# Scores, values and desk pieces of two steps as one block, and maxima over pairs of 512 columns

## The diff under test

Per chunk, the maxima of four query tiles were 16 pairs of 400 or 402 columns. They become 12 pairs of 512 columns, and one last unit with the 66 columns that are left of each of the four tiles. Each step now has one such unit. TensorE places it ahead of the scores in odd steps of a chunk and behind them in even steps; the values of two steps and at most one or two desk pieces follow in even steps (a piece at i + 0.5 stands behind the values). A chunk's maxima start three steps ahead of its predecessor's end, not two. ScalarE and VectorE take the pieces in the new order. The weights of a head pair are loaded earlier, and two tensors lie elsewhere in SBUF, with which the turning of the feed-forward weights (W pieces of the last window) starts earlier.

```diff
-HALF = 400
-MPIECES = [(0, HALF), (HALF, HALF), (2 * HALF, HALF + 2), (TE - HALF - 2, HALF + 2)]
-UNITS = (TOK // CHUNKS) * len(MPIECES)
+WIDE = TE // CHUNK
+REST = TE - WIDE * CHUNK
+UNITS = (TOK // CHUNKS) * WIDE + 1
...
-TURNED_AT = [39, 43, 45, 46, 47, 49, 50, 51]
+TURNED_AT = [26.5, 30.5, 36.5, 38.5, 39.5, 43.5, 49.5, 51.5]
...
-WITHIN_M = {2: "Q1", 5: "V0", 8: "V1", 11: "V2", 14: "V3"}
+WITHIN_M = {2: "Q1", 4: "V0", 6: "V1", 8: "V2", 10: "V3"}
 PROLOGUE = BEFORE_M + [WITHIN_M[n] for n in sorted(WITHIN_M)] + ["T0"]
-D_AT, OA_AT, OB_AT, T_AT, PREP_AT = 1, 5, 9, 11, (4, 8, 12)
+D_AT, OA_AT, OB_AT, T_AT, PREP_AT = 2.5, 6.5, 8.5, 10, (0.5, 10.5, 12.5)
...
-UNITS_AT = [1, 1, 1, 1, 2, 1, 2, 1, 2, 1, 1, 1, 1]
-UNITS_LAST_AT = [1, 1, 1, 1, 2, 1, 2, 1, 2, 1, 1, 1, 1]
-LEAD = 2
-VALUES_AT = {0: (-3, -2, -1), 2: (0, 1), 4: (2, 3), 6: (4, 5), 8: (6, 7), 10: (8, 9)}
+UNITS_AT = [1] * TT
+LEAD = 3
+VALUES_AT = {0: (-2, -1), 2: (0, 1), 4: (2, 3), 6: (4, 5), 8: (6, 7), 10: (8, 9), 12: (10,)}
 EARLY = sum(UNITS_AT[-LEAD:])
-NORMALISE_AT = {2: 0, 3: 1}
+NORMALISE_AT = {3: 0, 4: 1}
...
+def pieces_at(i, first=False, last=False):
+
+    order = desk_order(first, last)
+    return [order[at] for at in (i, i + 0.5) if at in order]
 
 
...
+            if b == 0:
+                xnT = sb("xnT", [P, KT, S])
+                ctxT = sb("ctxT", [P, KT, TE])
         ctx_nat = [v_pair[b][:, :, :] for b in range(2)]
-        xnT = sb("xnT", [P, KT, S])
-        ctxT = sb("ctxT", [P, KT, TE])
...
-        mx = sb("mx", [P, 2, TOK // CHUNKS, len(MPIECES)])
+        mx = sb("mx", [P, 2, TOK // CHUNKS, WIDE + 1])
...
                 for c in range(1, CHUNKS):
                     send_shift(p, c)
+                    if more and c in (1, 3):
+                        k = {1: "k", 3: "q"}[c]
+                        sp.wait_ge(desk_full, desk_before(p, k.upper() + "3") + 1)
+                        load(k, p + 2)
                 if not last:
                     send_shift(p, 0)
+                if more:
+                    sp.wait_ge(desk_full, desk_before(p, "V3") + 1)
+                    load("v", p + 2)
 
...
             def window(p, b, first=False, last=False):
                 for i in range(STEPS):
                     exp(p, i)
-                    name = desk_order(first, last).get(i)
-                    if name:
-                        desk_piece(p, name, 1 - b)
                     if i and i % TT == 0:
                         copy_o(p, i // TT - 1)
+                    for name in pieces_at(i, first, last):
+                        desk_piece(p, name, 1 - b)
...
             def unit_max(g, n, deep):
 
                 pair = mring[(g * UNITS + n) % 3] if deep else mb
-                j, u = n // len(MPIECES), n % len(MPIECES)
+                j, u = n // WIDE, n % WIDE
                 if n == 0 and not (isinstance(g, int) and g == 0):
                     dve.wait_ge(nm_ready, g)
                 dve.wait_ge(max_full, g * UNITS + (n + 1))
-                nc.vector.tensor_reduce(mx[:, :, j, u], pair[:, :].rearrange("p (h k) -> p h k", h=2)[:, :, 0:MPIECES[u][1]],
-                                        AX.X, ALU.max).then_inc(max_free, 1)
+                heads = pair[:, :].rearrange("p (h k) -> p h k", h=2)
+                if n < UNITS - 1:
+                    nc.vector.tensor_reduce(mx[:, :, j, u], heads, AX.X, ALU.max).then_inc(max_free, 1)
+                else:
+                    rest = heads[:, :, 0:TOK // CHUNKS * REST].rearrange("p h (j k) -> p h j k", k=REST)
+                    nc.vector.tensor_reduce(mx[:, :, :, WIDE], rest, AX.X, ALU.max).then_inc(max_free, 1)
...
                     for n in units[1:]:
                         unit_max(p * CHUNKS + chunk, n, False)
-                    name = desk_order(first, last).get(i)
-                    if name:
+                    for name in pieces_at(i, first, last):
                         desk_piece(p, name, 1 - b)
...
-                k0, w = MPIECES[u]
-                for h in range(2):
-                    own = slice(h * D, (h + 1) * D)
-                    last = mm(pair[:, h * CHUNK:h * CHUNK + w], q_hi[b][own, j * P:(j + 1) * P],
-                              k_hi[b][own, k0:k0 + w])
+                if n < UNITS - 1:
+                    parts = [(0, c * 4 + n // WIDE, n % WIDE * CHUNK, CHUNK)]
+                else:
+                    parts = [(REST * j, c * 4 + j, WIDE * CHUNK, REST) for j in range(TOK // CHUNKS)]
+                for at, j, k0, w in parts:
+                    for h in range(2):
+                        own = slice(h * D, (h + 1) * D)
+                        last = mm(pair[:, h * CHUNK + at:h * CHUNK + at + w], q_hi[b][own, j * P:(j + 1) * P],
+                                  k_hi[b][own, k0:k0 + w])
                 last.then_inc(max_full, 1)
 
...
                     ub = b if chunk < CHUNKS else 1 - b
 
+                    before, after = (units, []) if i % TT % 2 else ([], units)
+                    for n in before:
+                        unit_scores(*ahead, n, ub, False)
                     scores(p, i, b)
-                    for n in units[:1]:
+                    for n in after:
                         unit_scores(*ahead, n, ub, False)
-                    name = desk_order(first, last).get(i)
-                    if name:
-                        desk_piece(p, name, 1 - b)
+                    order = desk_order(first, last)
+                    if i in order:
+                        desk_piece(p, order[i], 1 - b)
                     if i:
                         for t in VALUES_AT.get(i % TT, ()):
                             values(p, i - i % TT + t, b)
-                    for n in units[1:]:
-                        unit_scores(*ahead, n, ub, False)
+                    if i + 0.5 in order:
+                        desk_piece(p, order[i + 0.5], 1 - b)
                 for t in VALUES_AT[0]:
                     values(p, STEPS + t, b)
 
```

More of the change, by code:

```diff
@@ L119, in units_at @@
     c, t = i // TT, i % TT
-    table = UNITS_LAST_AT if last else UNITS_AT
+    table = UNITS_AT
     if t < TT - LEAD:
@@ L132, in ug_made @@
     return 2 * (it + 1) - sum(1 for t in DVE_UP if t <= it)
-assert sum(UNITS_AT) == sum(UNITS_LAST_AT) == UNITS and sum(UNITS_LAST_AT[-LEAD:]) == EARLY
+assert sum(UNITS_AT) == UNITS
 def gated_block(nc, x, ctx, g_xattn, g_ffn, wq, wk, wv, wo, w_gate, w_up, w_down, out):
@@ L370, in send_shift, with window @@
                                  nmT[4 * h:4 * h + 4, :].bitcast(F32)).then_inc(shift_in, 16)
[L372 to L381, removed]
+            def window(p, b, first=False, last=False, more=True):
+                if first:
+                    sp.wait_ge(desk_full, desk_before(p, "Q3+") + 1)
                     load("q", p + 1)
-                else:
+                if last:
                     sp.wait_ge(pv_done, p * STEPS)
@@ L404, in _ @@
             sp.dma_start(w_o[:, :], wo_v[0]).then_inc(wo_in, 16)
+            sp.wait_ge(desk_full, desk_before(-1, "K3") + 1)
+            load("k", 1)
+            sp.wait_ge(desk_full, desk_before(-1, "V3") + 1)
+            load("v", 1)
             sp.wait_ge(zeroed, 2)
@@ L407, in _ @@
             window(0, 0, first=True)
-            with sp.Fori(0, PAIRS // 2 - 1) as n:
+            with sp.Fori(0, PAIRS // 2 - 2) as n:
                 window(1 + 2 * n, 1)
                 window(2 + 2 * n, 0)
-            window(PAIRS - 1, 1, last=True)
+            window(PAIRS - 3, 1)
+            window(PAIRS - 2, 0, more=False)
+            window(PAIRS - 1, 1, last=True, more=False)
             sp.wait_ge(desk_full, desk_before(PAIRS, "Ob3'") + 1)
@@ L1010, in unit_scores @@
                 pair = mring[(c * UNITS + n) % 3] if deep else mb
-                j, u = c * 4 + n // len(MPIECES), n % len(MPIECES)
                 if n == 0:
```

## The program it belongs to

```python
# x (1, 2048, 256), ctx (1, 1601, 256); H = 16 heads of D = 64
Q = einsum('bsm,hmd->bhsd', layernorm(x), Wq)
K = einsum('bsm,hmd->bhsd', ctx, Wk)
V = einsum('bsm,hmd->bhsd', ctx, Wv)
A = softmax(Q @ K^T / 8, axis=-1)
x = x + tanh(g_xattn[0]) * (concat_heads(A @ V) @ Wo)
x = x + tanh(g_ffn[0]) * ffn(layernorm(x))      # quantised, not touched
```

## Baseline

| | |
|---|---|
| time, median of 3 runs (lowest to highest) | 1550.43 us (1549.19 to 1553.89) |
| profiled execution: time, span | 1551.16 us, 1549.4 us |
| TensorE matmuls busy | 1406.3 us (91%) |
| GpSimd, VectorE, ScalarE busy | 953.3 us (62%), 861.7 us (56%), 592.3 us (38%) |
| mean granted TensorE clock | 0.964 of full speed |
| VectorE's reductions of maxima, 128x2 from 128x800 | 500, of 995 ns in the mean |
| TensorE idle ahead of the matmuls into `mb` | 32.4 us, 29.3 of them for that reduction |

### Its profile

The page is one execution under the profiler, slowest core; times in us unless marked ns, Lnnn a source line. Parts: engine busy times, 40 slices in busy tenths (PEclk is TensorE's granted clock), DMA queues, the critical chain, the costliest instruction groups (busy, mean ns, idle before and its releaser), DMA issues.

```text
span 1549.4 us, 21260 instructions
## 1 busy us (share of the span) xinstructions
PE 1406.3 (91%) x7728; PEld 736.2 (48%) x7728; DVE 861.7 (56%) x1079; ACT 592.3 (38%) x681; POOL 953.3 (62%) x412
## 2 busy tenths in 40 slices
PE   6899999999999999999999999999999989789228
PEld 4444544445444544454445444544454444367127
DVE  6555445554555455545554555455555885567981
ACT  2343333433333333333333333333333333336640
POOL 0376677767676767667767676677767777511340
PEclk9999999999999999999999999999999999879659
DMA  4000000000000000000000000000001000000001
GB/s 111 11 1 1 1 11 5 1 1 11 5 1 1 9 8 1 1 2 14 1 1 1 12 5 1 1 11 4 1 1 42 5 1 1 21 1 0 0 0 55
DMA packets 24438, 13.95 MB, mean 9 GB/s; under 512 B 13962, under 2 KB 24076, under 8 KB 24332
## 3 DMA queue, kind: packets, MB, share of 16 engines
q1 hardware_dynamic: 24332, 12.53, 3.0%
HBM read 10.29 MB, written 2.10 MB: 8 GB/s over the span
## 4 chain that ended last, share of the span: by engine, by line
PE 75%; DVE 17%; issue 5%; POOL 2%; ACT 1%; DMA 1%; DVEq 0%; SPq 0%; ACTq 0%; POOLq 0%
PE ob L933 25%; PE scores L933 22%; PE desk L933 17%; PE mb L933 9%; DVE mx L692 8%; DVE lanes L813 2%; DVE o_sb L733 1%; DVE q_lo L660 1%; DVE gate L887 1%; PE scores L950 1%; DVE k_lo L660 1%; DVE w_nat L753 0%; DVE up L863 0%; POOL gate L478 0%; DVE st L639 0%
## 5 line engine op out<-in xcount | busy, mean ns | idle before, releaser
L452 POOL TENSOR_TENSOR psum_p<-psum_p,ring 128x1024 f32<-128x1024 f32 (+1 forms) x352 | 835.7, 2374 | 243.0 <-ACT ring L550 222.5
L692 DVE TENSOR_REDUCE mx<-mb 128x2 f32<-128x800 f32 x500 | 497.3, 995 | 540.6 <-PE mb L933 540.1
L550 ACT ACTIVATE ring<-scores 128x1024 f32<-128x1024 f32 (+1 forms) x416 | 425.8, 1024 | 614.6 <-PE scores L933 611.4
L933 PE MATMUL ob<-ring,v_pair 128*64 128x512 f32 (+1 forms) x1664 | 400.5, 605 | 0.0
L933 PE MATMUL mb<-k_hi,q_hi 64*128 64x400 f32 x1000 | 203.1, 402 | 32.4 <-DVE mx L692 29.3
L933 PE MATMUL scores<-q_hi,k_hi 64*128 64x512 f32 (+1 forms) x832 | 189.1, 451 | 10.3 <-DMA shift<-nmT 5.3
L933 PEld LDWEIGHTS ob<-ring,v_pair 128*64 128x64 f32 (+1 forms) x1664 | 102.6, 136 | 197.4 <-issue 192.1
L448 POOL TENSOR_TENSOR psum_p<-ring 128x1024 f32<-128x1024 f32 x32 | 77.2, 2413 | 182.1 <-PE desk L933 121.5
L933 PEld LDWEIGHTS mb<-k_hi,q_hi 64*128 64x128 f32 x1000 | 93.7, 184 | 200.6 <-DVE mx L692 143.7
L933 PE MATMUL scores<-q_hi,k_lo 64*128 64x512 f32 (+1 forms) x832 | 165.2, 393 | 0.0
L933 PE MATMUL scores<-shift,ones_r 64*128 64x512 f32 (+1 forms) x832 | 164.9, 392 | 0.0
(11 more groups left out here) (152 smaller groups left out, 1033.1 us busy)
## 6 DMA issues: line engine op xcount, KB each, us to landing
xacc<-in_x SPq DMA_DIRECT2D x4, 512.0 KB, 6.6
out<-xacc SPq DMA_DIRECT2D x4, 512.0 KB, 3.0
v_pair<-in_ctx SPq DMA_DIRECT2D x2, 768.0 KB
w_k<-in_L_xattn_Wk SPq DMA_DIRECT2D x16, 64.0 KB, 1.9
w_q<-in_L_xattn_Wq SPq DMA_DIRECT2D x16, 64.0 KB, 2.1
w_v<-in_L_xattn_Wv SPq DMA_DIRECT2D x16, 64.0 KB, 2.0
w_o<-in_L_xattn_Wo SPq DMA_DIRECT2D x8, 128.0 KB, 2.5
shift<-nmT SPq DMA_DIRECT2D x64, 2.0 KB
```

The costliest lines, as they stand in the source:

```text
L452: nc.gpsimd.tensor_tensor(acc, acc, ring[0:rows, i % RING, :], ALU.add)\
L550: nc.scalar.activation(ring[0:rows, i % RING, :], sc[i % 2][0:rows, :], ACT.Exp, scale=SCALE)\
L692: nc.vector.tensor_reduce(mx[:, :, j, u], pair[:, :].rearrange("p (h k) -> p h k", h=2)[:, :, 0:MPIECES[u][1]], AX.X, ALU.max).then_inc(ma ...
L933: return nc.tensor.matmul(out_, lhsT, rhs, start=start, stop=stop)
```

## Forecast, written ahead of the run

TensorE was taken to bound the kernel in attention; -2.6 - 0.85 + 0.85 + 0.5 + 0.2 = -1.9 us a chunk, 61 us over 32 chunks, 52 taken: 1498 us, range 1480 to 1528.

## On the chip

The kernel now needs 4.2% less time.

| | before | after |
|---|---|---|
| time, median (lowest to highest) | 1549.81 us (1548.16 to 1553.89) | 1485.96 us (1484.29 to 1486.45) |
| ratio to before, 95% interval | | 0.9582 (0.9562 to 0.9603) |
| profiled execution: time, span | 1551.16 us, 1549.4 us | 1484.29 us, 1482.5 us |
| TensorE, VectorE, ScalarE, GpSimd busy | 1406.3, 861.7, 592.3, 953.3 us | 1354.0, 841.6, 578.3, 954.6 us |
| mean granted TensorE clock | 0.964 | 0.963 |

A forecast was written before the change was run, and what follows sets the result against it.

The forecast's parts named there:

- Waits of the pairs: In attention, pairs of maxima waiting for VectorE to empty their one buffer: removing these waits and restarts saves 2.2 us a chunk.
- Desk pieces that wait: In attention on TensorE, desk pieces that wait between the streams: the change saves 0.4 us a chunk.
- Trips between scores: TensorE leaving the row-split scores and returning: eleven trips a chunk become seven, saving 0.85 us a chunk.
- The reduction of 1024 elements: VectorE's reduction of a wide pair of maxima: estimated at 1.23 us, from 995 ns for 800 elements.
- Late pairs behind Q and K pieces: VectorE does the low part first, so a block's second pair comes about 0.6 us late, five a head pair: 0.85 us a chunk.
- The normalisation delays one more pair: In each chunk, the normalisation makes one more pair of maxima late, adding 0.5 us.
- Short pairs: Four short pairs of maxima a chunk cost about 0.2 us more than the columns saved.
- waits not seen: Some waits the prediction did not see would remain, so of the 61 us summed only 52 were taken.
- The strongest counter-case: VectorE late for nearly every pair, 13 waits of 0.44 us a chunk: about 1620 us; slower was given 0.06.

## Looking back

### Why the prediction was right

**The main cause.** The kernel became 64 us faster (1549.8 to 1486.0 us, where 1498 was predicted, with a sum of 61 us of which 52 were taken) because TensorE hardly waits any more for the one buffer of the maxima. (A pair is called late where it starts more than 0.23 us, the usual distance, behind the start of the last pass of scores, and what is over 0.23 is its lateness; the work behind a late pair starts about 0.1 us later than usual, its restart.) In a window of 52 steps the late pairs with their restarts took 9.0 us before (21 of 0.33) and 2.7 after (5 of 0.44), and the window became 9.3 us shorter. A pair of maxima can follow another after about 1.7 us at the soonest, its reduction of 1221 ns and the handing over. In the changed kernel two steps of scores, 1.85 us of work, lie between the two pairs of a block, and values and pieces between one block and the next. Putting the pair of the odd steps behind its scores instead of ahead, and nothing else, brought 20 late pairs of 0.56 us into a window of 52 steps and took the kernel to 1556.75 us, 0.3% above the kernel before. So neither the wide pairs nor the block order carries the gain: with the wide maxima alone the kernel took 1527.1 us, 25 us faster, and with the block order and the narrow pairs 1568.2 us, 1% slower. They need each other: 16 pairs do not fit one to a step, so some stand between two steps of scores, and without the blocks wide pairs meet single steps.

**The terms of the sum, one by one.**

- *Waits of the pairs, 2.2 us a chunk with their restarts.* Right: the 9.0 us of a window of the kernel before are 2.25 us a chunk.
- *Desk pieces that wait, 0.4 us a chunk.* Somewhat too little: 20 pieces behind a pair started in the mean 0.11 us later than leaving the scores and a restart explain, 2.3 us a window, 0.6 a chunk, and in the changed kernel none waits there.
- *Trips between scores, which use TensorE split by rows, and other work: eleven to seven a chunk at 0.21 us, 0.85 us.* Nearly right in size. A window has 28 such trips where it had 43; with the two output pieces of a chunk put back on trips of their own, eight more cost 1.3 to 1.6 us in a window, 0.18 each, so 0.7 us a chunk. Yet the order is no gain by itself: with it and the narrow pairs the kernel took 1568.2 us.
- *The reduction of 1024 elements, estimated at 1.23 us.* It measured 1.221. The Trainium skill ("VectorE: DVE Perf Modes", the section on the errata of operations that read SBUF) gives (N + 151) / 0.96 ns for an fp32 addition of two tensors; put to this reduction, as an estimate, that is 1.224 us. The trace comes within 3 ns of that, although the operation and its source differ, which supports the figure here and no rule for reductions.
- *Late pairs behind Q and K pieces, where VectorE first does the low part, which waits for ScalarE's copy; five a head pair of about 0.6 us, 0.85 us a chunk.* Right cause and right number, somewhat less each: five late pairs of 0.44 us, with 0.1 of restart, so 0.7 us a chunk. The profile shows the chain behind a K piece, which ended at 822.40 (start us, busy us):

```profile
822.40 0.49 PE L947 MATMUL mb<-k_hi,q_hi 64*128 64x512 f32 x2
822.51 0.60 ACT L515 ACTIVATE k_hi<-desk 128x512 fp32r<-128x512 f32 x1 [0.99 <-PE desk L947]
823.14 0.69 DVE L671 TENSOR_TENSOR k_lo<-desk,k_hi 128x512 fp32r<-128x512 f32 x1 [1.32 <-ACT k_hi L515]
823.75 1.22 DVE L705 TENSOR_REDUCE mx<-mb 128x2 f32<-128x1024 f32 x1
824.36 0.39 PE L947 MATMUL scores<-shift,ones_r 64*128 64x512 f32 x2
825.02 0.50 PE L947 MATMUL mb<-k_hi,q_hi 64*128 64x512 f32 x2 [0.26 <-ACT ring L562]
```

  The pair of 822.40 is reduced only at 823.75, behind copy and low part; the reduction ends at 824.97 and the next pair starts at 825.02, 0.43 us after it could have. (The wait is put down to ScalarE there, whose exponential ended at about the same time; VectorE's line shows who it was.) With the projection pieces moved away from that place no such late pair was left, and the kernel took 1491.0 us, as more trips and other waits came in their place.
- *The normalisation delays one more pair, 0.5 us a chunk.* Too much: 0.2 us, behind values that hide the rest.
- *Short pairs, 0.2 us a chunk.* Too little: the four pairs of 66 columns and the pass behind them take 0.35 us more than their columns.

The terms as measured make -2.3 us a chunk, and the windows of the middle gave -2.3 to -2.4 (161.7 to 152.4 us in four chunks), where the sum had -1.9. The 9 us that were taken off the sum for waits not seen were not needed: such waits inside the windows were no more than counted. That the total of 64 us came so near the sum of 61 is in part luck: 32 chunks of 2.35 would be 75 us, but the last window gained only 5.1 us where a window of the middle gained 9.4, and the end lost 4.5, neither of which was in the sum.

**What the prediction left out** is the end. The denominators' piece moved from step 1 to behind step 2, and GpSimd's sum of the next chunk, twelve additions of 2.4 us, can start only then. Before, GpSimd waited for ScalarE most of the time; after, for the denominators alone (between 460 and 1100 us, the first line before, the second after):

```profile
POOL psum_p L452 <- ACT ring L550: 118.9, 110, 2.5
```

```profile
POOL psum_p L460 <- PE desk L947: 139.8, 17, 9.0
```

Inside the windows this is hidden, as the chunk still takes 38 us. In the last chunk nothing is left to hide it: the chain that ended last runs through GpSimd from 1244.85 on, and TensorE waits for it before the last denominators, 6.1 us where it had been 0.6.

```profile
1243.81 0.88 PE desk L947 x4
1244.75 0.09 issue
1244.85 2.40 POOL psum_p L460
...
1272.54 2.35 POOL psum_p L464
1274.93 2.00 PE desk L947 x4
```

Those 5.5 us cover the 4.5 us by which the stretch from the last window to the end became longer. All five kernels with the block order wait 5.7 to 6.1 us there, the kernel before and the one with the wide pairs alone 0.6, so the order brings it. That it is the denominators' place in that order follows from the chain; a run with that piece alone moved back was not made.

**The strongest counter-case** was VectorE late for nearly every pair and about 1620 us. The kernel with the pairs of odd steps behind their scores is the mild form of it: five late pairs a chunk of 0.56 us were enough for 1556.75 us.

### What to carry to other kernels

A buffer that one engine fills and another empties sets a shortest distance between two fillings; put work of at least that length between each two of them, and count the distance from start to start, with the handing over, not by the sums of idle time. Before a change of order is judged by its parts, place the parts in time: here one half was worth 25 us, the other cost 16, and together they gave 64. A piece that leaves the critical path's neighbourhood later can still hold up another engine; look at what is left of its slack in the last round, where nothing follows that hides it.

### What the runs showed of the hardware

- Leaving the row-split scores costs about 0.1 us and returning to them another 0.1: around an output piece on a trip of its own the last pass ahead took 0.32 us to the next start and the first behind 0.34, in place of 0.23. Values followed by the denominators' piece, both split by columns (128*64), took 1.77 us to the next start (825.45 to 827.22 in the changed kernel), and values followed at once by work of another split 1.86 to 1.87 (801.70 to 803.56). The Trainium skill ("TensorEngine Tiling (Array Packing)", Key Properties) says that changing the tiling mode, and not only the tile, drains TensorE. The trace agrees, with about 0.1 us for each change.
- TensorE's clock can fall for a few us in the middle of the attention, behind a stop of about 1.4 us, and these traces do not show what decides whether it does. With two projection pieces of a chunk on trips of their own, after stops of 1.45 and 1.32 us, the granted clock was 0.51 from 520 to 526 us, the lower of the two levels (1.2 and 2.4 GHz): a pass of scores took 0.43 us instead of 0.23, and the window 156.9 us, where the same window of the changed kernel, with one stop, of 1.60 us, took 154.0. In the same run stops of 1.31 and 1.32 us, as close together, left the passes at 0.23 (825.92 to 829.24). With the two output pieces on trips of their own one stop of 1.42 us was followed by 3.4 us at 0.50, and with the block order and narrow pairs one of 1.37 us by as much; in the changed kernel stops of 1.60 and 1.67 us were not.
